# Four of sixteen one-hot rows of a routing moved to ScalarE, and the fillers behind one sum left out

### Which function is being tuned?

```python
x = x + xattn(ctx, ctx, layernorm(x), ssm_kernel, D, 8)    # x: (8, 128, 256)
h = layernorm(x)
probs = softmax(h @ Wr)                                    # 8 experts
topk_w, topk_idx = top_k(probs, 2)
topk_w = topk_w / sum(topk_w)
for i in range(8):
    w_i = sum(topk_w * (topk_idx == i))
    x = x + w_i * ((silu(h @ Wg[i]) * (h @ Wu[i])) @ Wd[i])
```

### Which lines change?

Rows 12 to 15 of `at_row` are made by ScalarE: with d = slot_row - iota, a Square activation writes d², and a Relu activation of 1 - d² leaves 1 where d is 0, and 0 elsewhere, since d is a whole number. VectorE makes rows 0 to 11 as before. ScalarE's eight activations stand behind the normalisation of the last tiles, ahead of the copy of X and the exponential. TensorE's index sum waits for the last four rows on a semaphore of their own. The three fillers behind the sum of slot weights are left out.

```diff
-    CLOCK0, CLOCK_C, CLOCK3, CLOCK1, CLOCK2 = 6, 4, 4, 5, 3
+    DVE_ROWS = 12
+    CLOCK0, CLOCK_C, CLOCK3, CLOCK1 = 6, 4, 4, 5
...
             normalise(2, PAIR[3])
+            act.wait_ge(s_rowat, 1)
+            act.wait_ge(s_rowat, 1)
+            for n in range(DVE_ROWS, NT):
+                nc.scalar.activation(at_row[:, n, :], iota_rb[:], ACT.Square, bias=slot_row[:, n:n + 1],
+                                     scale=-1.0).then_inc(s_square, 1)
+            for n in range(DVE_ROWS, NT):
+                act.wait_ge(s_square, n - DVE_ROWS + 1)
+                nc.scalar.activation(at_row[:, n, :], at_row[:, n, :], ACT.Relu, bias=warm[:, 0:1],
+                                     scale=-1.0).then_inc(s_rowa, 1)
             nc.scalar.copy(X[:, PAIR[3], :], X1_ps[3]).then_inc(s_kept3, 1)
...
-            n = mark(nc.vector.scalar_tensor_tensor(slot_row[:], slot_blk[:], SNAP, slot_f[:], ALU.subtract,
-                                                    ALU.subtract))
+            nc.vector.scalar_tensor_tensor(slot_row[:], slot_blk[:], SNAP, slot_f[:], ALU.subtract, ALU.subtract
+                                           ).then_inc(s_rowat, 1)
             settle(ln)
             tt(gap[:], gap[:], rstd[1][:], ALU.mult).then_inc(s_gap, 1)
-            settle(n)
+            dve.wait_ge(s_rowat, 1)
...
-            for n in range(NT):
+            for n in range(DVE_ROWS):
                 nc.vector.tensor_scalar(at_row[:, n, :], iota_rb[:], slot_row[:, n:n + 1], None,
                                         ALU.is_equal).then_inc(s_row0, 1)
...
             for n in range(NT):
-                pe.wait_ge(s_row0, n + 1)
+                if n < DVE_ROWS:
+                    pe.wait_ge(s_row0, n + 1)
+                else:
+                    pe.wait_ge(s_rowa, n - DVE_ROWS + 1)
                 last = nc.tensor.matmul(index_ps[:, 0:2, :].rearrange("p n k -> p (n k)"), at_row[:, n, :],
                                         payload[:, n, 0:2].rearrange("p n k -> p (n k)"), start=n == 0,
                                         stop=n == NT - 1)
...
             last.then_inc(s_wslot, 1)
-            keep_clock(Z0[:, 0, :], CLOCK2)
```

More of the change, by code:

```diff
@@ L244, in xattn_moe_kernel @@
         s_row0 = sem("s_row0")
+        s_rowat = sem("s_rowat")
+        s_square = sem("s_square")
+        s_rowa = sem("s_rowa")
         s_step = sem("s_step")
```

### Where does the old version spend its time?

The page is one execution under the profiler, slowest core; times in us unless marked ns, Lnnn a source line. Parts: engine busy times, 40 slices in busy tenths (PEclk is TensorE's granted clock), DMA queues, the critical chain, the costliest instruction groups (busy, mean ns, idle before and its releaser), DMA issues.

```text
span 161.8 us, 2708 instructions
## 1 busy us (share of the span) xinstructions
PE 127.0 (79%) x671; PEld 90.5 (56%) x672; DVE 100.9 (62%) x279; ACT 72.9 (45%) x167; POOL 102.6 (63%) x103
## 2 busy tenths in 40 slices
PE   4469958999999999802979999999999999970000
PEld 1164624655755755502447888888988888850000
DVE  0774799699999999879933543544434444220372
ACT  2718319895465130059412464555556555550000
POOL 7953775999999999500387377777777763452000
PEclk9955996899999999965569999999999999998555
DMA  3949956155745700007033222333334341012994
GB/s 103 288 84 323 353 163 219 34 115 169 232 131 166 235 0 4 0 21 240 0 97 97 69 95 88 112 97 97 97 99 117 88 117 66 32 65 81 260 342 160
DMA packets 17752, 20.86 MB, mean 129 GB/s; under 512 B 2288, under 2 KB 16144, under 8 KB 17744
## 3 DMA queue, kind: packets, MB, share of 16 engines
q1 hardware_dynamic: 14112, 13.37, 27.2%
q0 software_dynamic: 2400, 6.56, 13.6%
q10 hardware_dynamic: 1232, 0.84, 1.6%
HBM read 15.62 MB, written 5.14 MB: 128 GB/s over the span
## 4 chain that ended last, share of the span: by engine, by line
PE 64%; DVE 16%; DMA 5%; POOL 5%; issue 4%; ACT 3%; SPq 1%; POOLq 0%; DVEq 0%
PE x_banks L1098 7%; PE x_banks L1099 7%; PE x_banks L1100 7%; PE Z L970 6%; PE Z L972 5%; PE Z L971 5%; DMA oT<-choice_rows 3%; PE Z L1098 3%; PE Z L1100 3%; PE Z L1133 3%; PE Z L1099 3%; PE x_banks L1112 3%; PE x_banks L937 3%; DVE terms L633 3%; PE x_banks L1003 2%
## 5 line engine op out<-in xcount | busy, mean ns | idle before, releaser
L454 POOL DMA_INDIRECT terms<-xn_rows,src_tok x23 | 22.9, 996 | 19.3 <-DVE src_tok L636 12.3
L472 POOL DMA_INDIRECT choice_rows<-terms,dst_row x23 | 22.6, 985 | 14.6 <-ACT terms L605 9.7
L426 POOL TENSOR_TENSOR w_lo<-w_raw,w_hi 128x1536 fp32r<-128x1536 f32 x8 | 27.6, 3448 | 3.0 <-ACT w_hi L520 3.0
L633 DVE TENSOR_TENSOR terms<-Z,qx 128x640 f32<-128x640 f32 (+1 forms) x32 | 20.5, 686 | 5.1 <-PE Z L972 4.9
L305 POOL TENSOR_TENSOR kv<-kx 128x640 f32<-128x640 f32 x15 | 18.5, 1247 | 5.7 <-PE Z L972 3.6
L633 DVE TENSOR_TENSOR C<-x_banks,C 128x256 f32<-128x256 f32 x23 | 9.8, 425 | 19.3 <-ACT C L591 19.3
L1098 PE MATMUL x_banks<-w_hi,xh 128*128 x46 | 20.0, 434 | 0.7 <-DVE xl L633 0.7
L633 DVE TENSOR_TENSOR xl<-x_banks,xh 128x256 fp32r<-128x256 f32 x23 | 9.7, 424 | 14.4 <-ACT xh L585 14.4
L1100 PE MATMUL x_banks<-w_hi,xl 128*128 x46 | 18.2, 396 | 0.0
L1099 PE MATMUL x_banks<-w_lo,xh 128*128 x46 | 18.1, 395 | 0.0
L591 ACT ACTIVATE C<-x_banks 128x256 f32<-128x256 f32 x23 | 8.8, 384 | 19.8 <-PE x_banks L1100 19.8
(11 more groups left out here) (158 smaller groups left out, 253.8 us busy)
## 6 DMA issues: line engine op xcount, KB each, us to landing
toep<-kpad SPq DMA_DIRECT2D x16, 128.0 KB, 4.3
w_raw<-in_L_ffn_Wg SPq DMA_DIRECT2D x8, 256.0 KB, 4.2
w_raw<-in_L_ffn_Wu SPq DMA_DIRECT2D x8, 256.0 KB, 4.3
w_raw<-in_L_ffn_Wd SPq DMA_DIRECT2D x8, 256.0 KB, 4.9
xn_rows<-Q SPq DMA_DIRECT2D x4, 256.0 KB, 2.1
C<-choice_rows SPq DMA_DIRECT2D x4, 256.0 KB, 4.7
oT<-choice_rows SPq DMA_DIRECT2D x4, 256.0 KB, 5.3
C<-in_ctx SPq DMA_DIRECT2D x6, 128.0 KB, 4.4
```

The costliest lines, as they stand in the source:

```text
L426: nc.gpsimd.tensor_tensor(w_lo[:, e, :], w_raw[:, s, :], w_hi_f[:, e, :], ALU.subtract).then_inc(s_lo, 1)
L454: pool.indirect_dma_start(rows[:, k % 4, :], None, xn_d, bass.IndirectOffsetOnAxis(ap=src_tok[:, k:k + 1], axis=0)).then_inc(s_gath[k % 4] ...
L472: pool.indirect_dma_start(y_d, bass.IndirectOffsetOnAxis(ap=dst_row[:, n:n + 1], axis=0), ys[:, n % 4, :], None).then_inc(s_scat[n % 4], 16)
L633: return nc.vector.tensor_tensor(dst, a, b, op)
```

### What were the times without the change?

| | |
|---|---|
| time, median of 3 runs (lowest to highest) | 163.01 us (162.93 to 165.15) |
| the profiled execution: time, span | 163.96 us, 161.8 us |
| mean granted TensorE clock | 0.886 |
| busy PE / DVE / ACT / POOL | 127.0 / 100.9 / 72.9 / 102.6 us |
| share of the chain that ended last: PE, DVE, DMA, POOL, ACT | 64%, 16%, 5%, 5%, 3% |

### What was predicted before the run?

Routing, 75 to 84 us, was taken as bound by a serial chain through VectorE, ScalarE and TensorE, with busy TensorE carrying any delay to the end. Sum: 163.0 - 0.1 + 2.3 (clock) = 165.2 us, range 163.2 to 166.5.

### Did it help?

Run time went up by 1.9%.

| | before | after |
|---|---|---|
| time, median of 4 runs each (lowest to highest) | 162.97 us (162.28 to 165.15) | 166.12 us (165.75 to 166.45) |
| the profiled execution: time, span | 163.96 us, 161.8 us | 166.17 us, 164.2 us |
| mean granted TensorE clock | 0.886 | 0.87 |

The ratio is 1.0194, with a 95% interval of 1.0147 to 1.0241: slower, by about 3.2 us. One thing has to be known to read the ratios here: the executions of one kernel scatter (nineteen of the kernel before took 161.85 to 165.12 us), and a ratio leaves out those more than 1.5% above their kernel's fastest, so where this matters the median of all executions stands beside it.

What follows compares the result with a forecast made beforehand.

Steps and rivals of the forecast that it cites:

- The total: Whole kernel: 163.0 - 0.1 + 2.3 = 165.2 us, range 163.2 to 166.5; within 2%: 0.79, slower by over 2%: 0.19.
- ScalarE keeps up, and the index sum ends 0.4 us earlier: Routing stretch: eight activations at 0.3 us each, 2.4 in all, ending near 77.5; index sum and first gather about 0.4 earlier.
- The exponential is late: ScalarE's queue in routing: put off by 2.4 us, it ends near 79.5, and VectorE's weight chain slips by about 1.1 us.
- The sum of slot weights ends near 83.8, and the missing fillers cancel that: End of routing: sum ends near 83.8 instead of 82.66, three fillers (1.28 us) go; the two cancel to 0.1 us.
- The clock: Start of the expert loop: full clock comes some 3 to 6 us later, costing 1.0 to 2.8 us, likeliest 2.3.
- The two halves of the change: Around the sum of slot weights: missing fillers and a longer TensorE idle stretch, together raising the clock 3 to 6 us later.

### Why was the prediction right, and which of its steps missed?

The main cause: ScalarE's eight activations put off the exponential, TensorE stood idle 2.4 us ahead of the sum of slot weights, and the expert loop, in which TensorE hardly pauses (5.89 us busy of 5.90), then ran at half clock for its first 5.9 us (84.9 to 90.8) and lost 2.64 us. With that idle stretch filled with seven more fillers, and all else of the change kept, the kernel took 163.31 us in place of 166.12; with the same idle stretch made in the kernel before, by leaving out four fillers ahead of the sum, it took 165.31 in place of 163.18. The fillers left out behind the sum have a share that is not settled (below).

- **The total.** 165.2 us was forecast, within 163.2 to 166.5; 166.12 was measured. The two profiled executions differ by 2.4 us of span, which the clock (+2.64) and the earlier loop (-0.26) account for. The medians differ by 3.15. The profiled execution of before, at 163.96, was itself 1.0 above its median. A likely source of that stands in its trace: the clock was at half from about 9 to 15.5 us too, as in the profile of the kernel after, but in none of the traces of five variants of the two kernels. How much of the 3.15 us comes from this was not traced.
- **ScalarE keeps up, and the index sum ends 0.4 us earlier.** Right: the eight activations that make the four rows took 2.33 us on the chain against 2.4 forecast, and the reduction behind the index sum started 0.47 us earlier. The Trainium skill, "ScalarE: Activation LUTs", section "What ACT_TABLE_LOAD costs", gives 280 ns + 0.833 ns for each element with a bias held in memory, less 93 ns back to back: an estimate from the page of 294 ns at 128 elements. The trace agrees: four took 1.16 us, 290 ns each, and a table load 1.28 us, which the page has at 1283 ns. The page adds a drain of about 1380 ns to each switch of tables; that doesn't show here, as the copy ahead of the load ends at 77.85, the load at 79.15, and the next activation starts at 79.17.
- **The exponential is late.** Right: it ended at 79.46, 79.5 was forecast, and VectorE's chain of the weights began 1.11 us later, where 1.1 was forecast.
- **The sum of slot weights ends near 83.8, and the missing fillers cancel that.** Nearly, and by two misses against each other: TensorE began the sum 1.38 us later (82.93 against 81.55) and not 1.1, as VectorE's chain of the weights itself took 0.27 us longer, and then ran it at full clock in 0.72 us and not in 1.12. So it ended at 83.65, and the loop started 0.26 us earlier, not 0.1.
- **The clock.** The forecast was that, without the fillers behind the sum and with a longer idle stretch ahead of it, the clock would stay at half and rise only 3 to 6 us later than about 83.8. In the profiled execution this step missed in its mechanism: the clock rose earlier than before, at 80.6 behind the five fillers ahead of the sum, stayed full through the idle stretch, fell back as the loop began, and returned at about 90.8. That the size came out near all the same, 2.64 us against 2.3, is in part luck. In the traces of four variants the clock took the course that was forecast, at half from about 70 to 71.5 us on until well inside the loop: until about 91 with the three fillers put back and four rows on ScalarE, 90 with two rows and these fillers (where TensorE had waited only 0.73 us), 88.5 with the idle stretch made without ScalarE, and 86.7 with nothing but the fillers left out. Only one execution of the changed kernel was traced, so which of the two is usual in it is not known.
- **The two halves of the change.** The forecast named both as reasons for the late clock and did not divide the loss between them. With the three fillers put back alone the kernel took 166.47 us, so they can't save it. What they are worth without the late exponential stays open: left out alone, the ten executions lie between 161.69 and 166.12, and their median of 164.55 is 1.3 us above that of the kernel before.
- **The rule behind it.** At half clock matmuls of 512 columns followed each other at 0.43 us, at full clock at 0.23. The Trainium skill, "TensorE: Matmul & The Clock Gate", section "HAM oscillation — how this bites in real kernels", describes a kernel that is throttled again each time TensorE waits for data between bursts, there for about 3 to 5 us. The trace of the changed kernel agrees in kind, behind a shorter wait: the burst of fillers ended at 80.5, TensorE waited 2.41 us, and the clock was at half at 84.1.
- **The price of a late side chain.** The exponential was off the path that starts the gathers, and was only 1.1 us late at its user. Its price was paid by another engine, later, and was more than twice as large (2.64 us of the loop).

### What carries over to other kernels?

Work moved to a less busy engine is paid by what stands behind it in that engine's queue: look for the next thing that another engine takes from there, and put the new work behind it (not tested here), or move only as much as fits ahead of it (two rows instead of four fitted here, without a gain: 163.14 us against 163.18). Where TensorE is about to enter a stretch without a pause, check the granted clock at its start, not only the time of its start: an idle stretch of a few microseconds ahead of it may cost more than the delay that made it. Fillers belong into the wait that is there after the change: seven more of them in it brought the time back to 163.31 us, while the three of the old place, put back behind the sum, left it at 166.47.

### What did the runs show of the hardware that was not expected?

- The clock did not follow the work at once: in the profile of the changed kernel it rose at 80.6 us, as the fillers had just ended, was full for the 2.3 us in which TensorE did nothing, and went to half at about 84, after TensorE had begun to work again at 82.93.
- A TensorE marked busy and a full clock did not go together: in the same profile, from 76 to 80 us, TensorE was marked busy without a gap, with matmuls of 46 and 23 columns and then fillers, and the clock was granted at 0.5 throughout.
- The same program gets the clock at different places in different executions. The two kernels and five variants of them run the same program until about 74 us, and yet the clock first fell to half at about 9 us in the traces of the kernels before and after, at about 24 to 25 us in those of four variants, and only at 71 us in that of four rows with the fillers kept. The Trainium skill, "TensorE: Matmul & The Clock Gate", section "Part 1: The HAM clock gate (the "warmup" mystery)", says that the point of the transition varies from run to run; these traces agree. With two rows on ScalarE, seven executions took 162.48 to 163.59 us and four 164.65 to 166.53; only one of the eleven was traced, and what parts them was not tested.
